# One staged pipeline of node-tile pairs from the third layer's output to the attention's tables, with the first-row fetch issued in the attention's stage

## The diff under test

In `layers`, the third layer's products are turned round: the weight matrix is the stationary operand, and the sum has features on partitions and nodes in columns. The factor `rs_in` is therefore needed along a row: 25 products with `ident`, in seven batches (`spread`), put it in `rs_row`, copied out by ScalarE (`row_out`), and VectorE multiplies with it where it copied before. ScalarE's copy to `h_now` also gives the sum of each feature over the group (`pair_sums`). `batch_norm` and `project` are replaced by one stage, `middle`: the mean and the variance of a feature are one number per partition, and 13 pairs of tiles go through normalisation, transposes, residual, layer norm, projection and stores as one software pipeline. The edge weights' part of `q` is folded into eight more columns of the weights, and the skip bias into the last bias row. The fetch of the first `q` rows and their write into `q_starts` move to the start of the attention's stage; the loads of `q_starts` there wait for the write. The row mask of the preparation is gone.

```diff
+                rs_row = nc.alloc_sbuf_tensor_at("ly_rs_row", [P, NT * P], F32, offset=h_low_at)
...
-                                for i in range(len(tiles(g))):
-                                    last = nc.tensor.matmul(here[:, i * D:(i + 1) * D], aT(g, 0)[:, i * P:(i + 1) * P], wm[:, W_L2, :], start=True, stop=True)
+                                last = nc.tensor.matmul(here[:, 0:width(g)], wm[:, W_L2, :], aT(g, 0)[:, 0:width(g)], start=True, stop=True)
                             last.then_inc(c["mm"], 1)
+
+                        def spread(g, b):
+                            if g == 2 * NG:
+                                if b < 2:
+                                    c.ready(pe, "at", g - 2 + b)
+                                else:
+                                    c.ready(pe, "rowed", b - 2)
+                                for i, j in enumerate(range(4 * b, min(4 * b + 4, NT))):
+                                    last = nc.tensor.matmul(ps_t[b % 2][:, i * P:(i + 1) * P], rs_in[:, j:j + 1].broadcast_to([P, P]), ident[:, :], start=True, stop=True)
+                                last.then_inc(c["spread"], 1)
 
                         for g in range(3 * NG):
                             if g % NG == 0:
                                 aggregate(g, range(early(g)))
                                 if g > 0:
                                     product(g - 1)
+                                for b in range(2):
+                                    spread(g, b)
                                 aggregate(g + 1, range(early(g)))
+                                for b in range(2, 4):
+                                    spread(g, b)
                                 aggregate(g, range(early(g), NT))
+                                for b in range(4, 6):
+                                    spread(g, b)
                                 remainder(g)
+                                spread(g, 6)
...
                         def finished(g):
                             c.ready(act, "mm", g)
-                            for i, m in enumerate(tiles(g)):
-                                j = m - 2 * NT
-                                last = nc.scalar.activation(h_now[:, j, :], ps_h[g % 2][:, i * D:(i + 1) * D], ACT.Copy, scale=rs_in[:, j:j + 1])
-                            last.then_inc(c["h2"], 1)
+                            at = tiles(g)[0] % NT * P
+                            nc.scalar.activation(h_now[:, :, :].rearrange("p j f -> p (j f)")[:, at:at + width(g)], ps_h[g % 2][:, 0:width(g)], ACT.Copy,
+                                                 accum_out=pair_sums[:, g - 2 * NG:g - 2 * NG + 1]).then_inc(c["h2"], 1)
+
+                        def row_out(b):
+                            c.ready(act, "spread", b)
+                            at, end = 4 * b * P, min(4 * b + 4, NT) * P
+                            nc.scalar.activation(rs_row[:, at:end], ps_t[b % 2][:, 0:end - at], ACT.Copy).then_inc(c["rowed"], 1)
 
                         convert(0)
                         convert(1)
                         in_steps(0, 2 * NG, [(2, root), (1, near), (2, norm), (2, scale), (1, relu), (0, corr_high), (0, move), (0, evict), (0, ahead)])
+                        c.ready(act, "agg", 2 * NG - 1)
+                        for b in range(7):
+                            row_out(b)
                         in_steps(2 * NG, 3 * NG, [(0, corr_high), (1, finished), (0, ahead)])
...
-                                dve.tensor_copy(aT(g, 0)[:, 0:width(g)], ps_a[g % 2][:, 0:width(g)]).then_inc(c["right"], 1)
+                                if g < 2 * NG:
+                                    dve.tensor_copy(aT(g, 0)[:, 0:width(g)], ps_a[g % 2][:, 0:width(g)]).then_inc(c["right"], 1)
+                                else:
+                                    c.ready(dve, "rowed", 6)
+                                    at = tiles(g)[0] % NT * P
+                                    dve.tensor_tensor(aT(g, 0)[:, 0:width(g)], ps_a[g % 2][:, 0:width(g)], rs_row[:, at:at + width(g)], ALU.mult).then_inc(c["right"], 1)
...
-        def batch_norm():
...
-        def project():
...
+        def middle():
...
                     @block.sync
                     def _(sp):
+                        for n in range(NT):
+                            c.ready(sp, "q", n)
+                            sp.dma_start(q_table[n * P:(n + 1) * P, :], q_all[:, n, :]).then_inc(q_stored, 16)
                             c.ready(sp, "kv", n)
+                            sp.dma_start(kv_table[n * P:(n + 1) * P, :], kv_all[:, n, :]).then_inc(kv_stored, 16)
+                        sp.wait_ge(scattered, NT * 16)
+                        sp.wait_ge(q_stored, NT * 16)
+                        sp.wait_ge(kv_stored, NT * 16)
                     @block.gpsimd
                     def _(pool):
+                        for n in range(NT):
+                            c.ready(pool, "q", n)
+                            pool.indirect_dma_start(q_starts[:, :], bass.IndirectOffsetOnAxis(ap=start_row[:, n:n + 1], axis=0),
+                                                    q_all[:, n, :], None).then_inc(scattered, 16)
                     @block.tensor
                     def _(pe):
+                        for k, row in enumerate((B_G2, B_B2, B_Q + 3)):
+                            last = nc.tensor.matmul(ps_col[:, k:k + 1], bc[0:1, row, :], ones[0:1, 0:1], start=True, stop=True)
+                        last.then_inc(columns, 1)
+                        pe.wait_ge(folded, 1)
+                        nc.tensor.matmul(ps_row, b_skip[:, 0:1], wm[:, W_O, :], start=True, stop=True).then_inc(columns, 1)
+                        def back(g):
+                            c.ready(pe, "relu", g)
+                            c.free(pe, "res", g, 2)
+                            for i in range(len(tiles(g))):
+                                last = nc.tensor.transpose(ps_r[g % 2][:, i * P:(i + 1) * P], ring_r[g % 2][:, i * P:(i + 1) * P], ident[:, :])
+                            last.then_inc(c["back"], 1)
+                        def turn(g):
+                            c.ready(pe, "norm", g)
+                            c.free(pe, "at", g, 2)
+                            for i, n in enumerate(tiles(g)):
+                                last = nc.tensor.transpose(ps_t[g % 2][:, i * P:(i + 1) * P], x_now[:, n, :], ident[:, :])
+                            last.then_inc(c["tr"], 1)
+                        def product(g):
+                            c.ready(pe, "at", g)
+                            for i, n in enumerate(tiles(g)):
+                                if n < 2:
+                                    pe.wait_ge(folded, 2)
+                                c.free(pe, "q", n, 2)
+                                c.free(pe, "skip", n, 2)
+                                here = ring_x[g % 2][:, i * P:(i + 1) * P]
+                                nc.tensor.matmul(ps_q[n % 2][:, 0:QW], here, wq[:, :], start=True, stop=True)
+                                nc.tensor.matmul(ps_k[n % 2][:, 0:3 * D], here, wm[:, W_Q + 1:W_Q + 4, :].rearrange("p a f -> p (a f)"), start=True, stop=True).then_inc(c["mm"], 1)
+                        in_steps(0, NG, [(0, back), (3, turn), (4, product)])
                     @block.scalar
                     def _(act):
+                        act.wait_ge(total, 2)
+                        nc.scalar.activation(junk[:, :, :].rearrange("p j f -> p (j f)")[:, 0:N], flat[:, 0:N], ACT.Square, bias=col[:, 1:2],
+                                             accum_out=col[:, 2:3]).then_inc(spread, 1)
+                        act.wait_ge(spread, 1)
+                        nc.scalar.activation(col[:, 3:4], col[:, 2:3], ACT.Sqrt, scale=1.0 / N, bias=eps5[:, :]).then_inc(spread, 1)
+                        act.wait_ge(total, 5)
+                        def relu(g):
+                            c.free(act, "back", g, 2)
+                            at = tiles(g)[0] * P
+                            nc.scalar.activation(ring_r[g % 2][:, 0:width(g)], flat[:, at:at + width(g)], ACT.Relu, scale=gain, bias=offset).then_inc(c["relu"], 1)
+                        def square(g):
+                            c.ready(act, "back", g)
+                            for i, n in enumerate(tiles(g)):
+                                last = nc.scalar.activation(junk[:, n, :], ps_r[g % 2][:, i * P:(i + 1) * P], ACT.Square, accum_out=nrm[:, 0, n:n + 1])
+                            last.then_inc(c["sq"], 1)
+                            c.ready(act, "sq", g)
+                            nc.scalar.activation(span(nrm, g, 1), span(nrm, g, 0), ACT.Sqrt).then_inc(c["root"], 1)
+                        def root(g):
+                            c.ready(act, "var", g)
+                            nc.scalar.activation(span(std, g, 0), mv[:, tiles(g)[0]:tiles(g)[-1] + 1, 1], ACT.Sqrt, bias=eps5[:, :]).then_inc(c["std"], 1)
+                        def norm(g):
```

(162 more changed lines are left out.)

63 lines of the change are left out of this document (3 added, 60 removed).

## The computation

```python
# third layer
h = x * rsqrt(deg_out)[:, None]
h = segment_sum(h[src], dst) @ W
h = h * rsqrt(deg_in)[:, None]
h = (h - mean(h, axis=0)) * rsqrt(var(h, axis=0) + 1e-5) * gamma + beta
h = relu(h)
x = layernorm(x + h / clip(norm(h, axis=1), 1e-12))
# fourth layer, ahead of its edges
q, k, v = x @ Wq + bq, x @ Wk + bk, x @ Wv + bv       # 8 heads of 16
skip = x @ Wskip + bskip
# then attention over edges: alpha from q[dst], k[src] + e, and sums of v[src] + e by dst
out = (agg + skip) @ Wo + bo
```

## The kernel as it stood

| | before |
|---|---|
| median of three runs | 1890.89 us (1888.94 to 1895.5) |
| the profiled execution's own time | 1886.26 us |
| its span | 1884.5 us |
| TensorE busy | 1283.0 us (68%) |
| VectorE busy | 1160.8 us (62%) |
| ScalarE busy | 924.9 us (49%) |
| GpSimd busy | 1041.8 us (55%) |
| mean granted TensorE clock | 0.844 |

### Its profile

One profiled execution on the slowest core, in us unless ns is written; L12 is line 12 of the kernel. 1 busy time (PEld: TensorE's weight loads), 2 busy tenths in 40 slices (PEclk: granted clock), 3 DMA queues, 4 the chain that ended last, 5 costly groups with the idle time before them and its releaser, 6 DMA issues. The chain is left out here.

```text
span 1884.5 us, 31837 instructions
## 1 busy us (share of the span) xinstructions
PE 1283.0 (68%) x7804; PEld 1074.6 (57%) x7804; DVE 1160.8 (62%) x2941; ACT 924.9 (49%) x1879; POOL 1041.8 (55%) x961
## 2 busy tenths in 40 slices
PE   4576767999996889977999324456566665662671
PEld 2343435888785779977989211345555555551650
DVE  5899994777775446957521456455555655555725
ACT  0387776888880555524564131544454545430022
POOL 4777775777740033435634235677777777773211
PEclk9899898999999899988999658678777777876755
DMA  5244445999640454534545004798889888863001
GB/s 165 91 138 153 138 141 186 299 304 304 223 116 1 158 202 166 192 118 162 175 167 201 0 22 131 206 255 238 245 240 239 236 235 244 252 194 80 17 0 34
DMA packets 214314, 314.14 MB, mean 167 GB/s; under 512 B 31478, under 2 KB 159989, under 8 KB 214064
## 3 DMA queue, kind: packets, MB, share of 16 engines
q1 hardware_dynamic: 111376, 154.18, 26.0%
q0 software_dynamic: 33488, 81.02, 15.4%
q10 hardware_dynamic: 69328, 77.43, 12.8%
HBM read 223.87 MB, written 88.67 MB: 166 GB/s over the span
## 5 line engine op out<-in xcount | busy, mean ns | idle before, releaser
L1808 POOL DMA_INDIRECT e_kv<-kv_table,e_idx x392 | 394.0, 1005 | 129.4 <-issue 119.2
L441 POOL DMA_INDIRECT fr_ring<-table,src_i x392 | 389.6, 994 | 134.2 <-issue 117.3
L1822 PE MATMUL e_q<-e_qs,e_mask 128*128 128x136 f32 x784 | 163.9, 387 | 231.3 <-DVE e_wq L1923 190.9
L1822 PEld LDWEIGHTS e_q<-e_qs,e_mask 128*128 128x128 f32 x784 | 150.1, 283 | 238.0 <-issue 178.1
L1049 POOL CAST ly_af<-ly_au 128x3200 fp32r<-128x3200 uint16 x47 | 134.3, 2866 | 161.8 <-DVE ly_part L1390 74.0
L737 PE MATMUL fe_ps<-fe_space 128*128 128x400 bf16 x591 | 149.3, 397 | 78.6 <-DVE fe_space L829 65.2
L1110 PE MATMUL ly_ps<-ly_af,ly_x_high 128*128 128x256 f32 (+1 forms) x650 | 161.1, 289 | 11.5 <-ACT ly_af L1213 8.0
L737 PEld LDWEIGHTS fe_ps<-fe_space 128*128 128x128 bf16 x591 | 85.9, 145 | 141.9 <-issue 111.0
L829 DVE TENSOR_SCALAR fe_space<-fe_space,fr_key 128x400 bf16<-128x400 f16 x591 | 163.1, 341 | 2.6 <-PE fe_ps L737 1.9
L1920 DVE TENSOR_TENSOR e_prod<-e_q,e_kv 128x768 f32<-128x768 f32 x56 | 53.6, 957 | 174.9 <-DMA e_kv<-kv_table,e_idx 171.9
L1858 ACT ACTIVATE e_mask<-e_drow,e_neg_dst 128x128 f32<-128x128 uint16 x392 | 120.6, 388 | 82.8 <-DMA e_dh<-in_dsthead 60.9
(11 more groups left out here) (383 smaller groups left out, 2978.4 us busy)
## 6 DMA issues: line engine op xcount, KB each, us to landing
ly_au<-edge_counts SPq DMA_DIRECT2D x88, 800.0 KB, 4.5
sums_att<-e_row ACTq DMA_DIRECT2D x56, 532.0 KB, 4.2
q_starts<-fe_space SPq DMA_DIRECT2D x56, 476.0 KB
e_qs<-q_starts SPq DMA_DIRECT2D x56, 476.0 KB
fe_edge<-in_edgesT ACTq DMA_DIRECT2D x98, 256.0 KB
edge_counts<-fe_space ACTq DMA_DIRECT2D x25, 800.0 KB
e_drow<-dst_short SPq DMA_DIRECT2D x56, 224.0 KB
fr_ring<-table,src_i POOLq DMA_INDIRECT x392
```

Of the source, the lines that this page charges most:

```text
L441: pool.indirect_dma_start(f.ring[:, n % RB, t, 0:D], None, tab[0][:, :], bass.IndirectOffsetOnAxis(ap=src_i[:, at:at + 1].bitcast(U32), ax ...
L1808: pool.indirect_dma_start(kv[s][:, t, :], None, kv_table[:, :], bass.IndirectOffsetOnAxis(ap=idx[s][:, t:t + 1].bitcast(U32), axis=0)).the ...
L1822: last = nc.tensor.matmul(in_bank(ps_q, t, QW), mask[s][:, t, :], qs[s][:, t, :], start=True, stop=True)
```

## A guess before measuring

The prediction took a ScalarE-VectorE loop to set the new stage's step and GpSimd's gathers to pace the attention. A gain of 52 us, less 7 and 5, made 40 us: 1850 us, range 1836 to 1864.

## Measured

The kernel now needs 2.5% less time.

| | before | after |
|---|---|---|
| median | 1889.96 us (4 runs, 1888.94 to 1895.5) | 1844.12 us (4 runs, 1843.33 to 1844.79) |
| the profiled execution's own time | 1886.26 us | 1844.79 us |
| its span | 1884.5 us | 1843.1 us |
| TensorE, VectorE, ScalarE, GpSimd busy | 1283.0, 1160.8, 924.9, 1041.8 us | 1305.3, 1124.5, 940.7, 1018.4 us |
| mean granted TensorE clock | 0.844 | 0.846 |

The ratio after to before is 0.9751, with a 95% interval of 0.9731 to 0.9771: faster by 2.5%, 45.8 us by the medians. The spans of the two profiled executions differ by only 41.4 us. The two traces also differ by 3.0 us ahead of anything that was changed on the path, as the next views show.

What follows compares the result with a forecast made beforehand.

Steps and rivals of the forecast that it cites:

- a gain of 52 us in the replaced stages: Between the third layer and the attention, the new stage was to take 71 us instead of 123.6, so 52 us less.
- new products in the third layer: On TensorE in the third layer, 25 products spreading rs_in, each near 0.35 us, were to cost 7 us net.
- a fetch ahead of the attention's gathers: Four first-row fetches on GpSimd before the attention's gathers, at 0.97 us each and a gap, were to cost 5 us.
- The loop that sets a step: In the new stage, same-step waits between ScalarE and VectorE were to make a full step a loop of 4.7 us.
- The opening chain: At the new stage's start, a small reduction, one long square, a root and three small steps: about 5 us.
- The pairs: In the new stage, 13 pairs of tiles, at 4.7 us a step with filling and draining, were to take 62 us.
- The close with its last stores: At the new stage's end, the last stores were to take 4 us.
- 2 us that might hide: Of 9 us of spreading products, perhaps 2 us were to hide in waits at the third layer's start.
- later loads of `q_starts` are absorbed: In the attention, later q loads were to cost nothing, since the gathers run eight groups ahead.
- The strongest way to be slower: In the new stage, engines taking turns: a 10.7 us step, 139 us for 13, 1927 us in all; slower had chance 0.02.

## Looking back

### Why the prediction was right

The prediction was a gain of 40 us, to 1850 us, within 1836 to 1864; measured were 45.8 us and 1844.12 us. The direction, the mechanism and the signs of all three terms held: a gain of 52 us in the replaced stages, less 7 us for new products in the third layer, less 5 us for a fetch ahead of the attention's gathers.

**The main cause.** A batch norm over whole tensors, in which the engines mostly took turns, and a projection behind it became one stage in which 13 pairs of tiles overlap on four engines. From the batch norm's first reduction to the attention's first instruction 67.4 us passed where it was 123.6 us. The prediction put 71 us there, a gain of 52 us; it was 56.1. About 11.0 us of these come from the fetch that moved out of this stretch: put back at its end, the stretch took 78.4 us. The other 45 us come from the new stage itself, and they hang on overlap: with the same new operations and no overlap between pairs, the stage took 154.2 us and the kernel 1928.72 us, slower than before. The smaller amount of work alone (VectorE 40.8 us busy in it, before 78.7) did not pay. Whether overlap would have paid as much with the old operations was not tried.

**The loop that sets a step.** In a step each engine works on several pairs, each at another point of its way. The prediction said that a full step is a loop: VectorE's residual (the sum of the old rows and the normalised new ones) waits for ScalarE's squares, and ScalarE's copy of the skip part waits for VectorE's split, which writes `q`, `k` and `v` out of the products. It put the step at 4.7 us by estimate. The loop is in the trace, at 4.24 us, with waits of 1.10 us on one side and 0.96 and 0.26 us on the other. With the skip copy one step later these waits on the split went from the full steps, a step took 3.90 us and the stage 64.2 us.

**The term that was mis-sized.** It is the new stage's 71 us. The opening chain was put at 5 us and took 4.5 (1063.93 to 1068.38). The pairs were put at 62 us and took 56.9 (to the last skip copy at 1125.25). The close with its last stores was put at 4 us and took 6.1. The pairs came out shorter by about what the step did: 13 times 0.46 us is 6.0 us. Why the step was put too long is argued and not shown, as the 4.7 us was given without its parts. The likely reason is that durations of instructions were added up, while neighbours on one engine start before the one ahead has ended: ScalarE's skip copy at 1100.15 lasts 0.28 us and the square behind it starts at 1100.33, 0.18 us after it. The Trainium skill says so for ScalarE and VectorE in "Perfetto Trace Analysis", section Optimizing Scalar/DVE Operations: the profiled latency holds a write acknowledgement that overlaps with the next instruction. The trace agrees, with 0.18 us from start to start beside a duration of 0.28. ScalarE, put at 3.6 us a pair for nine activations and two accumulator reads, was busy only 2.9 us a pair (38.1 us from 1068 to 1126 us), though a pair has ten activations.

**The third layer.** Nine microseconds of products that spread `rs_in`, less 2 us that might hide, made 7 us. The stretch from the second layer's first correction to the third layer's end grew from 220.9 to 227.5 us, 6.6 us. The size was right, but in part by luck: the products kept TensorE busy for 7.2 us and not 9; with these products, their copies and the multiplication left out the stretch took 222.0 us, so they cost 5.5 us; and 1.1 us of the growth came from something that no run separates. That some of the products hides in waits fits the trace, where TensorE waited 4.03 us for the row copies and, without them, 2.87 us at about the same place for GpSimd.

**The fetch.** Five microseconds were to stand ahead of the gathers: from the attention's first instruction to the first gather it was 4.3 us before and 9.3 after, 5.0 more. That the later loads of `q_starts` are absorbed is borne out as far as these traces can tell: from the first gather to the end it was 702.4 and 702.5 us. Four kernels with other edits took 698.8 to 702.8 us there, so a cost of a microsecond or two would not be seen. With the fetch put back at the end of the stage before, the first gather came 5.4 us later, counted from the first reduction, and the kernel took 1847.6 us.

**The strongest way to be slower.** It was put as engines that take turns, with a step of 10.7 us and 1927 us in all. The kernel in which each pair goes through all its steps before the next one starts took 11.4 us a pair and 1928.72 us. TensorE, put at 4 us a pair at its lower clock, was busy 4.7 us a pair. What kept the change from that end were only the lags between its sections, that is, how many steps later each engine takes up a pair.

The rows give 56.1 - 6.6 - 5.0 = 44.5 us for the change, close to the medians' 45.8. The spans show 41.4 us, as the granted clock rose later in the first layer's node part in the profiled execution after (0.61 against 0.83 from 620 to 635 us), which cost 3.0 us in unchanged code.

### What to carry to other kernels

When a chain of whole-tensor operations is turned into a pipeline of tiles, follow one step through all engines in program order: a wait for a result of the same step makes a loop, and the loop's length, not an engine's work, is the step. Look for the loop right behind it before expecting its full gain, since moving one copy a step later cut 4.24 us only to 3.90 us. And measure stretches between marks that both kernels have, not between starts of the span: here 3 us of clock lay ahead of the change.

### What the runs showed of the hardware that was not expected

Without overlap between its pairs the new stage cost more than the sum of durations told, 11.4 us a pair against 9.4, and TensorE's granted clock was 0.60 over these pairs against 0.85 with overlap, so that the same products took 60.9 us instead of 38.3. Here engines that waited for one another slowed TensorE's part of the chain as well. A product of 384 columns took up to 1.49 us for its two passes where the granted clock was 0.50 (1.2 GHz, half of 2.4), and 0.81 us where it was 1.00. The Trainium skill tells in "TensorE: Matmul & The Clock Gate", Part 1, that the clock is gated by how busy TensorE has been recently; the two windows agree, with 60.94 of 142 us busy at 0.60 and 38.29 of 58 us at 0.85.

The same code at the same time ran at a granted clock of 0.61 to 0.83 in different kernels' traces (0.83, 0.61, 0.65, 0.78, 0.74 and 0.82 from 620 to 635 us in the six traces), and the first layer's first correction came up to 3 us later with it, at 712.4 to 715.4 us. The stretch from the attention's first gather to the end, whose work is the same in all six, took 698.8 to 702.8 us in the same traces. Both differences are as much as the smaller effects of this study, and why they are read from stretches of the trace.
